# Laplace attention stage: both sigmoids as tangents of half the argument, and the bias of queries and keys as a one-row product

### What is the reference?

```python
def silu(x):
    return x * jax.nn.sigmoid(x)
...
qk = silu(x @ wqk + bqk)
q = qk * gamma[0] + beta[0]
k = qk * gamma[1] + beta[1]
v = silu(x @ wv + bv)
sim = jnp.einsum('bid,bjd->bij', q, k) * (1.0 / S)
sim = sim + rel_pos_bias(S, rel_bias, DIM_QK ** 0.5)[None, :, :]
attn = laplacian_attn_fn(sim)        # (1 + erf((x - mu) / (std * sqrt(2)))) * 0.5
attn = jnp.where(causal_mask[None, :, :], 0.0, attn)
return jnp.einsum('bij,bjd->bid', attn, v)
```

### Which lines change?

Both ScalarE calls of Sigmoid become Tanh with a scale of 0.5. Since x * sigmoid(x) is 0.5 * x * (1 + tanh(x / 2)), VectorE multiplies by the tangent plus one. The half is put into the two scales of gamma once, near the start, for queries and keys, and into the weights (0.5 g + 0.25) for the values. The bias of queries and keys, until now read by ScalarE and VectorE as an operand for each partition, goes as a row of 128 into the memory of the row of positions, and TensorE adds it in bank 2 with a product of that row and 512 ones. TensorE and VectorE wait for its transfer at the stage's start.

```diff
@@ -1509,6 +1509,7 @@
 
 
 def laplace_tensor(pe, nc, m, s, f, stage):
+    pe.wait_ge(f.skewed, 32)
     front = Beside(front_tensor(pe, m, f.ahead, (0, 0, 0, 0, 0), 1))
 
     def body(new, now, late, done):
@@ -1518,7 +1519,8 @@
             xt_ready(pe, s, new, stage)
             if new[1]:
                 pe.wait_ge(f.queries, count(new, 1, 0))
-            pe.matmul(m.bank[2][:, :], f.wqk[:, :], xt, start=True, stop=True).then_inc(f.shared, 1)
+            pe.matmul(m.bank[2][:, :], f.wqk[:, :], xt, start=True, stop=False)
+            pe.matmul(m.bank[2][:, :], f.bqk, m.ones[0:1, :].unsqueeze(1).to_broadcast([1, TILES, P]), start=False, stop=True).then_inc(f.shared, 1)
             if new[1]:
                 pe.wait_ge(f.values_biased, count(new, 1, 0))
             for t in range(TILES):
@@ -1563,11 +1565,11 @@
             act.wait_ge(f.shared, count(new, 1, 1))
             if new[1]:
                 act.wait_ge(f.queries, count(new, 1, 0))
-            act.activation(f.sq[:, :], m.bank[2][:, :], ACT.Sigmoid, bias=f.bqk[:, :]).then_inc(f.gates, 1)
+            act.activation(f.sq[:, :], m.bank[2][:, :], ACT.Tanh, scale=0.5).then_inc(f.gates, 1)
             act.wait_ge(f.values_biased, count(new, 1, 1))
             if late:
                 act.wait_ge(f.values_made, count(late, 1, 1))
-            act.activation(f.sv[:, h, :], f.vb[:, h, :], ACT.Sigmoid).then_inc(f.value_gates, 1)
+            act.activation(f.sv[:, h, :], f.vb[:, h, :], ACT.Tanh, scale=0.5).then_inc(f.value_gates, 1)
         if now:
             n = now[1] % 2
             if done:
@@ -1591,7 +1593,8 @@
 
 def laplace_vector(dve, nc, m, s, f, stage):
     credit(dve, f.added, 1)
-    dve.wait_ge(f.skewed, 16)
+    dve.wait_ge(f.skewed, 32)
+    dve.wait_ge(f.row_kept, 2)
     steps = Steps(dve, f.steps, 1)
     ahead = Steps(dve, f.ahead_steps, 1)
     front = Beside(front_vector(dve, m, f.ahead, (0, 1, 2, 2)))
@@ -1621,7 +1624,7 @@
         if new:
             dve.wait_ge(f.gates, count(new, 1, 1))
             steps.begin(new)
-            steps.done(dve.scalar_tensor_tensor(f.qk[:, :], m.bank[2][:, :], f.bqk[:, :], f.sq[:, :], ALU.add, ALU.mult))
+            steps.done(dve.scalar_tensor_tensor(f.qk[:, :], f.sq[:, :], 1.0, m.bank[2][:, :], ALU.add, ALU.mult))
             if new[1]:
                 dve.wait_ge(f.scores, count(new, TILES, 0))
             dve.tensor_scalar(f.q[:, :], f.qk[:, :], f.gb[:, 0:1], f.gb[:, 2:3], ALU.mult, ALU.add).then_inc(f.queries, 1)
@@ -1629,10 +1632,10 @@
         if now:
             h = now[1] % 2
             dve.wait_ge(f.value_gates, count(now, 1, 1))
-            dve.tensor_tensor(f.v[:, h, :], f.vb[:, h, :], f.sv[:, h, :], ALU.mult).then_inc(f.values_made, 1)
+            dve.scalar_tensor_tensor(f.v[:, h, :], f.sv[:, h, :], 1.0, f.vb[:, h, :], ALU.add, ALU.mult).then_inc(f.values_made, 1)
         if late:
             dve.wait_ge(f.halves, count(late, 1, 1))
-            dve.tensor_scalar(f.p[:, :], g, 0.5, None, ALU.add).then_inc(f.weights, 1)
+            dve.tensor_scalar(f.p[:, :], g, 0.5, 0.25, ALU.mult, ALU.add).then_inc(f.weights, 1)
             dve.wait_ge(f.weights, count(late, 2, 1))
             for j in range(TILES):
                 at = slice(STARTS[j], STARTS[j] + P)
@@ -2061,12 +2064,13 @@
         sem("lap_" + n) for n in "steps row row_kept rows_stored skewed".split())
     f.signs, f.absolutes, f.phis, f.halves, f.inverses, f.ahead_steps, f.scalar_steps = (
         sem("lap_" + n) for n in "signs absolutes phis halves inverses ahead_steps scalar_steps".split())
-    f.wqk, f.wv, f.bqk, f.gb = sb("wqk", [P, P]), sb("wv", [P, P]), sb("bqk", [P, 1]), sb("gb", [P, 4])
+    f.wqk, f.wv, f.gb = sb("wqk", [P, P]), sb("wv", [P, P]), sb("gb", [P, 4])
     f.bv, f.toeplitz, f.causal = sb("bv", [P, S]), sb("toeplitz", [P, S]), sb("causal", [P, P])
     buckets, table, row = sb("buckets", [32, WINDOW]), sb("table", [32, 1]), sb("bias_row", [1, WINDOW])
-    loads += [(f.wqk[:, :], a["wqk"]), (f.wv[:, :], a["wv"]), (f.bqk[:, :], a["bqk"]), (f.gb[:, :], a["gb"]),
+    loads += [(f.wqk[:, :], a["wqk"]), (f.wv[:, :], a["wv"]), (f.gb[:, :], a["gb"]),
               (f.bv[:, :], a["bv"].partition_broadcast(P)), (f.causal[:, :], a["causal"]),
               (buckets[:, :], a["buckets"]), (table[:, :], a["table"])]
+    f.bqk = row[0:1, 0:P]
     scratch = nc.dram_tensor("bias_rows", (P * WINDOW,), F32)
     half = WINDOW // 2
 
@@ -2082,6 +2086,7 @@
             last = dve.tensor_scalar(row[:, n * half:(n + 1) * half], m.bank[6 + n][0:1, 0:half],
                                      math.sqrt(P) / DEVIATION, -CENTRE / DEVIATION, ALU.mult, ALU.add)
         last.then_inc(f.row_kept, 1)
+        dve.tensor_scalar(f.gb[:, 0:2], f.gb[:, 0:2], 0.5, None, ALU.mult).then_inc(f.row_kept, 1)
 
     def skew(sp):
 
@@ -2090,6 +2095,7 @@
         sp.dma_start(bass.AP(tensor=scratch, offset=0, ap=[[WINDOW, P], [1, WINDOW]]), row[0:1, :].unsqueeze(1).to_broadcast([1, P, WINDOW])).then_inc(f.rows_stored, 16)
         sp.wait_ge(f.rows_stored, 16)
         sp.dma_start(f.toeplitz[:, :], bass.AP(tensor=scratch, offset=P - 1, ap=[[WINDOW - 1, P], [1, S]])).then_inc(f.skewed, 16)
+        sp.dma_start(f.bqk, a["bqk"].rearrange("p o -> o p")).then_inc(f.skewed, 16)
 
     setup.late_tensor.append(look_up)
     setup.late_vector.append(scale)
```

### What did one profiled run look like?

How to read it: one execution, slowest core, us unless ns; L and a number is a source line. 1 busy time by engine, 2 the same in 40 slices (tenths; PEclk the granted TensorE clock), 3 DMA queues, 4 the chain that set the end, 5 groups by cost and what they waited for, 6 DMA issues and landing times. The chain is left out here.

```text
span 2067.4 us, 28314 instructions
## 1 busy us (share of the span) xinstructions
PE 1669.8 (81%) x8632; PEld 974.7 (47%) x8632; DVE 1583.5 (77%) x3206; ACT 1074.4 (52%) x1980; POOL 1014.0 (49%) x841
## 2 busy tenths in 40 slices
PE   4535985899999997894558897988988987986897
PEld 2324981232333232793437774444443443434795
DVE  6996557888888884454787656899899999998665
ACT  4441652466666676463883454545544544532363
POOL 5643781222112103474323664567667667573756
PEclk9665995899999999797788898998999999897999
DMA  9803224233333310133001440000000000000253
GB/s 251 100 0 43 74 72 89 39 41 49 48 48 41 42 17 19 52 95 104 0 0 52 121 118 23 1 0 1 1 0 0 0 0 0 0 1 0 71 150 103
DMA packets 132624, 96.44 MB, mean 47 GB/s; under 512 B 15368, under 2 KB 124976, under 8 KB 132368
## 3 DMA queue, kind: packets, MB, share of 16 engines
q1 hardware_dynamic: 121360, 72.02, 17.9%
q0 software_dynamic: 11136, 22.86, 3.5%
HBM read 37.87 MB, written 37.24 MB: 36 GB/s over the span
## 5 line engine op out<-in xcount | busy, mean ns | idle before, releaser
L2019 POOL TENSOR_TENSOR m_hc<-m_state,bc 128x512 f32<-128x512 f32 x256 | 352.5, 1378 | 205.7 <-DVE m_state L1948 205.6
L1370 DVE TENSOR_REDUCE maxima<-banks 128x1 f32<-128x512 f32 x512 | 319.9, 680 | 33.2 <-PE banks L1207 32.0
L1323 ACT ACTIVATE h_p<-banks 128x512 f32<-128x512 f32 x512 | 274.4, 598 | 110.0 <-PE banks L1215 108.2
L1948 DVE TENSOR_TENSOR_SCAN m_state<-banks,m_drive 128x512 f32<-128x512 f32 x256 | 310.5, 1213 | 25.2 <-ACT banks L1871 23.3
L1871 ACT ACTIVATE banks<-banks,rates 128x512 f32<-128x512 f32 x256 | 168.6, 661 | 302.0 <-PE banks L1706 301.3
L525 ACT ACTIVATE hid<-banks,slot 128x128 f32<-128x128 f32 x616 | 182.0, 367 | 102.5 <-PE banks L421 99.6
L1207 PE MATMUL banks<-ks,qs 128*128 128x512 bf16 x512 | 205.6, 405 | 34.9 <-DMA qs<-nothing 22.3
L421 PE MATMUL banks<-xt,slot 128*128 128x128 f32 x1232 | 183.8, 287 | 13.4 <-issue 9.4
L1215 PE MATMUL banks<-qs,ks 128*128 128x512 bf16 x512 | 190.5, 381 | 3.1 <-DMA qs<-h_less 1.4
L1942 DVE TENSOR_TENSOR m_drive<-banks,bc 128x512 f32<-128x512 f32 x256 | 171.6, 670 | 7.8 <-PE banks L1698 7.4
L429 PE MATMUL banks<-slot,hid 128*128 128x128 f32 x1232 | 175.9, 280 | 1.2 <-ACT hid L525 1.2
(11 more groups left out here) (557 smaller groups left out, 3309.1 us busy)
## 6 DMA issues: line engine op xcount, KB each, us to landing
qs<-part SPq DMA_DIRECT2D x144, 64.0 KB
ks<-part SPq DMA_DIRECT2D x144, 64.0 KB
xg<-sorted_x SPq DMA_DIRECT2D x28, 256.0 KB
sorted_y<-ys SPq DMA_DIRECT2D x28, 256.0 KB
xg<-rows SPq DMA_DIRECT2D x20, 258.0 KB
t1w<-in_t1w SPq DMA_DIRECT2D x16, 256.0 KB, 5.7
yg<-home SPq DMA_DIRECT2D x16, 256.0 KB
sorted_x<-zeros SPq DMA_DIRECT2D x2, 1984.0 KB, 10.1
```

The source lines that it names most:

```text
L1323: act.activation(f.p[:, slot % 2, j, :], m.bank[5 + item % SHIFTED_BANKS][:, :], ACT.Exp, scale=1.0 / math.sqrt(HD)).then_inc(f.exps, 1)
L1370: dve.reduce_max(f.maxima[:, tile, head:head + 1], m.bank[bank][:, :], AX_X).then_inc(f.ring_read, 1)
L1948: dve.tensor_tensor_scan(f.state[:, n % 4, :], m.bank[2 + n % 2][:, :], f.drive[:, n % 4, :], 0.0, ALU.mult, ALU.add).then_inc(f.states, 1)
L2019: pool.tensor_tensor(f.hc[:, n % 8, :], f.state[:, n % 4, :], f.bc[:, now[1] % 2, 1, :], ALU.mult).then_inc(f.weighed, 1)
```

### How fast was the old version?

| what | value |
|---|---|
| median time | 2068.15 us |
| profiled execution, its own time | 2069.14 us |
| profiled execution, span | 2067.4 us |
| TensorE, matmuls, busy | 1669.8 us (81%) |
| VectorE busy | 1583.5 us (77%) |
| ScalarE busy | 1074.4 us (52%) |
| GpSimd busy | 1014.0 us (49%) |
| first and last gate of queries and keys (`lap_sq`) | 961.2 and 1065.6 us |
| busy in 1025 to 1040 us: PE, DVE, ACT, POOL | 8.80, 11.80, 12.69, 4.56 us of 15 |
| granted TensorE clock, 1010 to 1025 and 1025 to 1040 us | 0.80, 0.88 |

### What was predicted before the run?

The Laplace stage was taken as bound by two loops, through ScalarE and TensorE, with no engine full. 3 + 2.5 - 2 = 3.5 us of loss gave 2071.7 us, 8 times in 10 between 2064.5 and 2077.5 us.

### Did it help?

The edit hardly moved the run time (+0.31%).

The kernel became slower by 6.2 us: 2075.14 us median (2072.98 to 2078.89, 8 runs) against 2068.97 us before (2066.84 to 2074.14, 8 runs). The ratio is 1.0031, with a 95% interval of 1.0019 to 1.0042. The profiled execution took 2076.93 us, with a span of 2075.1 us against 2067.4 us before.

What follows compares the result with a forecast made beforehand.

Steps and rivals of the forecast that it cites:

- Two loops of nearly equal length: Laplace stage: loops through ScalarE and TensorE together hold about 15.5 us per batch; value products' slack 0.2 or 1.4 us.
- the 3 us for six rounds: Laplace stage: a product of about 1.1 us delays the biased values some 0.9 us in one round of two.
- The sigmoid's load worth close to nothing: ScalarE, Laplace stage: the removed sigmoid table load ran in idle time, with 2.2 us waiting left; gain close to nothing.
- The first two rounds at 2.5 us: Laplace stage's first two rounds: biased values already wait for TensorE, so the product is paid in full, about 2.5 us.
- Two microseconds taken off for a clock that may rise and for what the two loops give each other: Laplace stage: 2 us subtracted from the loss for the loops' give and a clock rising with a busier TensorE.
- the strongest way to a faster kernel: ScalarE's loop: Gelu's load goes, 1.28 us a round, some 9 us, 2062 us; faster by over 0.2% had chance 0.14.

### Why was the prediction right in its direction and short in its size?

A round is counted here from one start of the biased values (`lap_vb`) to the next, in the profiled executions.

**The main cause.** The one-row product is the whole loss of 6.2 us. With the product and both sigmoids kept the kernel took 2077.38 us, 7.8 us more than the 2069.54 us of the kernel before on the same chip; with the tangents and no product it took 2067.80 us. The product costs because TensorE does it ahead of the values' products, for which VectorE stands idle: this wait grew from 5.7 to 14.6 us. Moved to where TensorE waits for queries and keys, in seven of eight batches, the same product left a loss of 0.12% (2071.39 us) in place of 0.31%.

**Two loops of nearly equal length, right; the 3 us for six rounds, met in part by luck.** The prediction said that a round is held at 15.5 us by one loop through ScalarE and one through TensorE, with slacks of 0.2 and 1.4 us in the second by turns, and that a product of 1.1 us would overrun it by 0.9 us in one round of two, 3 us over six rounds. ScalarE's loop sets the 15.5 us: without the product VectorE waits for TensorE in none of the rounds from the fourth on, and with the product behind the values' products and 0.6 us more in ScalarE's loop the rounds grew to 16.0 us. TensorE's loop is the next one: with the product in it, the five distances behind round 3 grew by 0.0, 0.8, 1.0, 0.5 and 0.2 us, which is not every other round, but 2.5 us in all. From round 2 to round 8 the changed kernel took 3.0 us more than before (96.43 against 93.40 us). The product cost 4.8 us there (against 91.63 us without it), and the tangents gave 1.8 us back in one round, of which the prediction's 3 us knew nothing.

**The sigmoid's load worth close to nothing, right for the steady rounds.** With seven of these loads gone and no product, the rounds did not shorten. In every other round the load ran in time in which ScalarE waited for the biased values for another 2 us, as the prediction read. In the others it came only after ScalarE's wait for TensorE, a round that the prediction did not price, and there too the values' gate was late by no more than 0.2 us:

```profile
1020.05 1.28 ACT L1566 ACT_TABLE_LOAD   x1 [1.35 <-PE banks L1521]
...
1021.93 0.62 ACT L1570 ACTIVATE lap_sv<-lap_vb 128x512 f32<-128x512 f32 x1
```

These are rows of the kernel before; its biased values were ready at 1021.72.

**The first two rounds at 2.5 us, too small; this is the term that was mis-sized.** The way to the biased values of round 2 took 4.7 us more (2.3 us to round 1, 2.4 us from there). The prediction priced the product by the mean of its group, 1.5 us at most. Round 1 runs at the lower of TensorE's two clocks, 1.2 GHz (granted clock 0.50), and there the product takes 2.07 us. In round 2 the clock fell while the product ran, from 1.00 over the products of queries and keys to 0.50 over those of the values; ahead of them TensorE had waited for 1.41 us:

```profile
974.93 1.13 PE L1522 MATMUL banks<-xt,wqk 128*128 128x512 f32 x2 [1.41 <-ACT xt L194]
...
975.99 1.40 PE L1523 MATMUL banks<-ones,bias_row 1*128 1x512 f32 x2
...
977.32 2.08 PE L1527 MATMUL banks<-wv,xt 128*128 128x128 f32 x8
```

These are rows of the changed kernel's timeline. Before the change the values' products of that round came at once behind those of queries and keys, still at 2.4 GHz (granted clock 1.00 over both), after a wait of 1.32 us:

```profile
972.25 1.13 PE L1521 MATMUL banks<-xt,wqk 128*128 128x512 f32 x2 [1.32 <-ACT xt L194]
973.22 1.05 PE L1525 MATMUL banks<-wv,xt 128*128 128x128 f32 x8
```

So the product cost its own 1.40 us and 1.03 us of the work behind it. Round 3 has it again, at 2.07 us: against the kernel without the product, the distance from round 2 to round 3 is 2.3 us longer. Taken together, the first three rounds pay 7.1 of the product's 9.5 us in the profiles (from the stage's first `xt` to the biased values of round 3 it is 29.7 us without it and 36.8 us with it), and about 3.2 us of this are what records at half clock took longer: 0.95 us for the product in rounds 1 and 3 each, 0.28 us in round 2, 1.03 us for the values' products in round 2.

**Two microseconds taken off for a clock that may rise and for what the two loops give each other, wrong; nearly the same sum came back from elsewhere, by luck.** The granted clock of the stage fell from 0.76 to 0.70. It was not the amount of work: with the product run ahead of the scores, or behind the values' products, it is 0.76 with as many products. What did come back is 1.8 us between rounds 2 and 3, from the tangents: without the product that distance fell from 15.77 to 13.95 us. Of this, 1.28 us is the table load ahead of Gelu, which is gone there, and 0.4 us the product of queries and keys of round 3, which found the better clock for a part of it (1.68 in place of 2.08 us). The prediction named Gelu's table as the strongest way to a faster kernel: the tangent lies in it, so that the load ahead of Gelu would go, 1.28 us a round. The tangent does lie in it; but the compiled program makes use of that in one round out of eight, and loads the table of Gelu before each Gelu in the other seven. No run tried another order of the calls to change this.

**The sum.** Worked out were 3 + 2.5 - 2 = 3.5 us; the profiles give 3.0 + 4.7 = 7.7 us, in which the 1.8 us of the tangents are already taken off the distance from round 2 to round 3. The runs' medians differ by 6.2 us, and 2075.14 us lies within the range that was forecast, 2064.5 to 2077.5 us.

### What carries over to other kernels?

When work moves to an engine that is not full, ask what that engine's next instruction is and who waits for it: 1.1 us on TensorE, which stood idle for 4 us or more at a stretch in each of these rounds, cost 0.2 to 1.1 us in four of five steady rounds (against the kernel without it) because it stood ahead of the products that VectorE was waiting for, and no more than 0.2 us in four of five where TensorE was waiting itself. Price the rounds that fill a pipeline by their own records and not by the mean: here they had no slack and ran for a good part at the lower clock. A table load taken out counts only if it stood in the loop that sets the pace: of the eight that went, the one ahead of Gelu brought its 1.28 us and a little more, and the seven ahead of the gate nothing that can be seen.

### What did the runs show of the hardware?

- A product over one row costs a full one: 1.12 us for its two records at 2.4 GHz and 2.07 us at 1.2 GHz, against 1.12 and 2.08 us for the product over 128 rows and the same 512 columns.
- The same work met different clocks by where it stood: with 16 more records of TensorE in the stage the granted clock over 955 to 1100 us was 0.70 and 0.71 with the product ahead of the values' products, and 0.76 in both other places, as before the change. Without the product it was 0.75. Why it fell in the first case is read from no row; the place of the product, and with it the order of the work, is what these kernels differ in.
- The tangent lies in two tables, as far as loads tell: in the stage's first two rounds it ran with no load since the expert stage's Gelu and none before the Gelu behind it (973.27 and 973.80 us without the product), and after that with Exp ahead and no load between.
- A table load cost its 1.28 us and hardly more: ahead of Gelu at 1022.57, before the change, the gate ended at 1022.55, the load took 1.28 us and Gelu began at 1023.86.
- VectorE's `lap_k` (one 128x512 operand in, float32) took 0.54 or 1.26 us: 1.26 us where it met GpSimd's normalisation, as at 1014.38, and 0.54 us where it came after that, as at 998.89. The two rows of each are from the changed kernel's timeline:

```profile
995.14 1.04 POOL L178 TENSOR_TENSOR xn<-xn,rstd 128x512 f32<-128x512 f32 x1
...
998.89 0.54 DVE L1631 TENSOR_SCALAR lap_k<-lap_qk,gb 128x512 f32<-128x512 f32 x1
...
1014.32 1.04 POOL L178 TENSOR_TENSOR xn<-xn,rstd 128x512 f32<-128x512 f32 x1
1014.38 1.26 DVE L1631 TENSOR_SCALAR lap_k<-lap_qk,gb 128x512 f32<-128x512 f32 x1
```

  The Trainium skill has this (SBUF — State Buffer, "SBUF: two separate sides"): VectorE and GpSimd share a pair of ports that one of them holds for a whole instruction, while the other waits, where VectorE's instruction has two operands in that memory or is in a mode that uses both ports. The rows agree with it: `lap_k` begins 0.06 us after GpSimd's multiplication and ends 0.28 us after it; which mode it was in they do not show.
- With `lap_vb` late, `lap_k` met GpSimd in two rounds and not in five, and its group's mean went from 993 to 719 ns. In the steady rounds this gave little back, since VectorE's multiplication by the sign (two operands) met GpSimd in its place and took 2.15 and 1.89 us and not 1.48 us: from the start of `lap_vb` to the end of `lap_k` it was 4.4 and 4.1 us in these two rounds, and 4.5 us before. The first of the two, in the changed kernel:

```profile
1027.86 1.04 POOL L174 TENSOR_TENSOR xn<-x,mean_var 128x512 f32<-128x512 f32 x1
1028.09 2.15 DVE L1623 SCALAR_TENSOR_TENSOR lap_g<-lap_g,lap_sign 128x1280 f32<-128x1280 f32 x1
1029.04 2.10 POOL L178 TENSOR_TENSOR xn<-xn,rstd 128x512 f32<-128x512 f32 x1
```
